# Storing pairs 1 and 2 of a pairwise product in two halves each

## The edit

The list of pieces is changed so that pairs 0, 1 and 2 each stand in it as two pieces of 8 fields; there are 19 pieces for 17. The loop on VectorE walks through the pieces of a pair instead of taking one piece for each. ScalarE's loop over the pieces issues 19 stores. The bytes stored are the same.

```diff
-PIECES = [(0, 0, HEAD_G), (0, HEAD_G, G)] + [(j, 0, G) for j in range(1, PAIRS)]
+PIECES = ([(j, g0, g0 + HEAD_G) for j in range(3) for g0 in (0, HEAD_G)]
+          + [(j, 0, G) for j in range(3, PAIRS)])
...
             multiply(1, 0, 0)
+            n = 2
             for q in (1, 2, 3):
                 dve.wait_ge(proj_ready, q + 1)
                 for k, j in enumerate(GROUPS[q]):
-                    multiply(j + 1, q, k)
+                    while n < len(PIECES) and PIECES[n][0] == j:
+                        multiply(n, q, k)
+                        n += 1
```

## The computation

```python
# inputs_A, inputs_B: (512, 32, 64) f32, W: (32, 64, 64) f32
proj = jnp.einsum('bfe,fde->bfd', inputs_A, W)
p = proj[:, :, None, :] * inputs_B[:, None, :, :]      # (512, 32, 32, 64)
return p.reshape(512, 32 * 32, 64)
```

## Where the time went without the edit

| | us |
|---|---|
| time, median of 3 (58.33 to 58.43) | 58.33 |
| the profiled execution's own time | 58.75 |
| its span on the slowest core | 57.0 |
| VectorE (DVE) busy | 35.4 |
| TensorE (PE) busy | 6.8 |

### Its profile

How to read it: one execution, slowest core, us unless ns; L and a number is a source line. 1 busy time by engine, 2 the same in 40 slices (tenths; PEclk the granted TensorE clock), 3 DMA queues, 4 the chain that set the end, 5 groups by cost and what they waited for, 6 DMA issues and landing times.

```text
span 57.0 us, 227 instructions; the slowest of 8 cores (56.4 to 57.0 us)
## 1 busy us (share of the span) xinstructions
PE 6.8 (12%) x80; PEld 6.2 (11%) x80; DVE 35.4 (62%) x17; POOL 1.7 (3%) x5
## 2 busy tenths in 40 slices
PE   0030060089980000000000000000000000000000
PEld 0020050089970000000000000000000000000000
DVE  0008089999999999999999999999910000000000
POOL 1000000900000000000000000000000000000000
DMA  0789988599999999999999999999999999999970
GB/s 0 215 254 225 243 312 335 233 385 437 403 357 334 362 380 334 374 351 357 339 345 345 368 357 362 368 339 351 362 322 374 368 351 368 345 339 345 362 276 6
DMA packets 2880, 18.35 MB, mean 322 GB/s; under 512 B 320, under 2 KB 320, under 8 KB 960
## 3 DMA queue, kind: packets, MB, share of 16 engines
q10 hardware_dynamic: 2448, 16.78, 82.3%
q1 hardware_dynamic: 432, 1.57, 10.3%
HBM read 1.57 MB, written 16.78 MB: 322 GB/s over the span
## 4 chain that ended last, share of the span: by engine, by line
DVE 56%; DMA 11%; DVEq 4%; SPq 1%; issue 0%
DVE products_sb L135 56%; DMA inputs_sb<-middle 11%; DVEq L50 4%; SPq L78 1%
## 5 line engine op out<-in xcount | busy, mean ns | idle before, releaser
L135 DVE TENSOR_TENSOR products_sb<-ps_proj,inputs_sb 128x2048 f32<-128x2048 f32 (+1 forms) x17 | 35.4, 2157 | 6.1 <-PE ps_proj L105 4.3
L121 PE MATMUL ps_proj<-inputs_sb,a_twice 64*128 64x64 f32 x48 | 5.4, 419 | 3.3 <-POOL a_twice L94 3.3
L121 PEld LDWEIGHTS ps_proj<-inputs_sb,a_twice 64*128 64x128 f32 x48 | 5.2, 328 | 3.5 <-POOL a_twice L94 3.5
L105 PE MATMUL ps_proj<-inputs_sb 64*64 64x64 f32 x32 | 1.4, 325 | 6.8 <-DMA inputs_sb<-head 3.7
L105 PEld LDWEIGHTS ps_proj<-inputs_sb 64*64 64x64 f32 x32 | 1.0, 213 | 7.0 <-DMA inputs_sb<-head 3.7
L94 POOL COPY a_twice<-inputs_sb 128x1536 f32<-128x1536 f32 x1 | 1.5, 1462 | 9.6 <-DMA inputs_sb<-far 9.6
L160 POOL MEMSET const-float32-0.0<- 128x1 f32 x1 | 0.1, 98 | 0.2 <-issue 0.2
L160 POOL MEMSET const-bfloat16-1.0<- 128x1 bf16 x1 | 0.1, 101 | 0.0
L160 POOL MEMSET const-uint8-127<- 128x1 uint8 x1 | 0.1, 101 | 0.0
L160 POOL MEMSET const-float32-1.0<- 128x1 f32 x1 | 0.1, 98 | 0.0
## 6 DMA issues: line engine op xcount, KB each, us to landing
products<-products_sb ACTq DMA_DIRECT2D x15, 1024.0 KB, 9.9
products<-products_sb ACTq DMA_DIRECT2D x2, 512.0 KB, 4.8
inputs_sb<-far SPq DMA_DIRECT2D x1, 768.0 KB, 8.4
inputs_sb<-middle SPq DMA_DIRECT2D x1, 448.0 KB, 6.1
inputs_sb<-head SPq DMA_DIRECT2D x1, 320.0 KB, 2.9
```

Of the source, the lines that this page charges most:

```text
L105: last = nc.tensor.matmul(ps_proj[half * ROWS:(half + 1) * ROWS, q, h, k * E:(k + 1) * E], aw[rows, 0:ROWS], aw[rows, ROWS:AW], start=True ...
L121: last = nc.tensor.matmul(ps_proj[:, q, h, k * E:(k + 1) * E], a_twice[rows, j - DOUBLED, :, :].rearrange("p o r -> p (o r)"), aw_sb[rows, ...
L135: nc.vector.tensor_tensor(products[:, a:z].rearrange("p (h g e) -> p h g e", h=2, e=E), proj.to_broadcast(shape), b.to_broadcast(shape), A ...
```

## Expected

The stream of stores was taken to set the end, so only DMA time lost early could be won: a lead of 0.34 us, nearer 0.7 at a steady rate, taken as 0.38, giving 57.95 us, range 57.55 to 58.40.

## Timing with the edit

Slower: a run takes 0.58% more time than it did.

| | kernel before, us | changed kernel, us | ratio, 95% interval |
|---|---|---|---|
| first comparison, 6 executions each | 58.41 (58.33 to 58.60) | 58.74 (58.72 to 58.91) | 1.0058 [1.0037, 1.0079] |
| again, 17 and 12 executions | 58.62 (58.47 to 59.08) | 58.86 (58.61 to 59.19) | 1.0026 [0.9996, 1.0057] |

The first comparison has a loss of 0.33 us; the second has less and reaches no difference. A gain is out in both. The changed kernel's profiled execution took 58.72 us and its slowest core's span is 56.9 us. That of the kernel before (58.75 us, span 57.0) lies above all six of its timed executions, so the two spans can't be compared to a tenth.

A forecast was written before the change was run, and what follows sets the result against it.

The forecast's parts named there:

- the stores set the end: Stream of stores in 20 to 30 us: DMA share 1.01 at 353 GB/s, VectorE finished by 41.48 us.
- a hole of the store queue stood near 11 us: Store queue, 10.5 to 11.5 us: shares 0.48 and 0.12, blamed on the wait for pair 1's whole product.
- the fear that VectorE, late with pair 3, would leave the queue dry near 16 us: Queue dry from 15.7 to 16.4 us; with extra stores and VectorE's delay outweighs the lead, 58.55 us; slower given 0.15.
- One price: VectorE, pairs 1 and 2: two halves take 2.44 us against about 2.21 a pair, 0.47 us of delay.
- the lead of 0.12 MB: Stores out at 16.4 us: at most 3.15 MB changed against about 3.03 MB before, 0.34 us at 353 GB/s.
- The hole's 0.70 us: Store queue, 10.5 to 11.5 us: idle time summed from the two shares, not all of it gain.
- three whole pairs by 16.4 us: Changed kernel's stores: at most three pairs, 3.15 MB, out by 16.4 us, as pair 3 is not yet there.

## Review

### Why the prediction was wrong

It forecast 57.95 us, a gain of 0.38, with a range of 57.55 to 58.40; the changed kernel took 58.74 beside 58.41, and 58.86 beside 58.62 in the second comparison.

What held: the stores set the end (354 GB/s at a share of 1.01 in 20 to 45 us, VectorE done by 42 us, while stores went on beyond 54); a hole of the store queue stood near 11 us, and its cause was the wait for the whole product of pair 1; the halves closed it, with shares of 0.96 to 1.04 on all eight cores in 9.5 to 12.5 us; and the fear that VectorE, late with pair 3, would leave the queue dry near 16 us was not borne out, as the share in 12.5 to 16 us is 1.02 to 1.05 on all eight.

One price was put too high. Two half products for a whole one were to make VectorE 0.23 us later for each of pairs 1 and 2, 0.47 in all. That set the duration of a half (1.22 us, which overlaps the next) against the busy time per whole product (2.21 us). VectorE's run of products took 34.32 us for 34.19, only 0.13 more. This error went against the change, so it is not why the gain failed to come.

The step that failed is the lead of 0.12 MB, 0.34 us, that the changed kernel was to have at 16.4 us and keep. Measured from 9.5 us on, about where the two kernels' stores begin to differ, and as the mean of the eight cores, the lead was 26 KB, 0.07 us, at 16 us and 53 KB, 0.15 us, at 20 us, and the time shows none at the end. The forecast lead rested on two readings. The hole's 0.70 us came from the slowest core alone; over the eight cores it is 0.40 us. And it was seen that the kernel before owed part of its rate to the time behind the hole, but the changed kernel was given three whole pairs by 16.4 us without asking what rate its queue would keep without the hole. It fell to 367 GB/s in 12.5 to 16 us, where the kernel before ran at 395.

The main cause of the measured outcome is that the kernel before already got the hole's idle time back. Its stores ran at 395 GB/s in 12.5 to 16 us, behind a mean hole of 0.40 us, and at 354 from 20 us on. Without the hole the fast stretch comes earlier and is over sooner: the changed kernel ran at 404 GB/s in 9.5 to 12.5 us and then at 367.

That the filled hole is worth nothing, and that no other cost of the change hides a gain, is shown by opening the hole again in the changed kernel. With one more half product of VectorE ahead of pair 1, written to a buffer that nothing reads, the mean hole was (1.015 - 0.848) x 3 = 0.50 us, the rate behind it 394 GB/s again, and the time that of the kernel before (ratio 0.9996 [0.9969, 1.0022]), though every product from pair 1 on came 1.13 us later and the halves and the two further stores were still there.

What is given back has a limit. In the kernel before, the same half product left a mean idle time of 1.43 us and took 0.83 us more [0.60, 1.06]; three of them left 3.68 us and took 3.29 more [3.00, 3.58]. So some 0.4 to 0.7 us of idle time cost nothing and the rest is lost, and the hole of 0.40 us lies within the free part. The rates give a like size: about 415 GB/s for about 4 us behind a wide hole is 244 KB, or 0.69 us, more than 354 GB/s would bring.

Where the small loss of 0.15 to 0.33 us comes from isn't settled. It isn't the two further stores (halving pairs 12 and 13 instead took 0.9996 [0.9961, 1.0031] of the time before, storing pairs 1 and 2 in halves that were made whole 0.9984 [0.9957, 1.0010]), and not VectorE's further work (made in halves and stored whole 0.9990 [0.9959, 1.0020]). It is seen only where the hole is filled. The mean span of the eight cores agrees with a loss: in the second comparison it is 56.61 us for 56.41, over 12 and 17 executions. The traces have the rate in 20 to 45 us at 353.1 and 352.2 GB/s for 354.0, over 25 us a shortfall of 23 to 45 KB, or 0.06 to 0.13 us, which takes back a part of the lead at 20 us; one profile of each can't show more.

### What to carry to other kernels

Before idle time of a saturated queue is counted as a gain, look at the rate behind it: if it lies above the steady rate for some time, the idle time is partly or wholly repaid, and the bytes at a later common time tell what is left. Read a hole on every core, not on the slowest one alone: here its hole was nearly twice the mean. To see whether an idle time costs anything, widen it first: that is one spare instruction, and it shows where the loss begins. And price a split instruction by the distance of the starts, not by its duration: here halves of 1.22 us started 1.13 us apart.

### What the runs showed of the hardware that was not expected

Behind a mean idle time of 0.4 us the stores of the eight cores ran at 395 GB/s in 12.5 to 16 us, behind 1.4 us at 415, and at about 354 from 20 us on. With pairs 1 and 2 stored in halves it was 394 and 395 GB/s behind holes of 0.5 and 0.4 us. Behind 3.7 us the burst was no longer than behind 1.4. It looks as if about 0.24 MB per core could be taken in ahead of the memory and then had to be worked off; that is an estimate from these rates, and where these bytes stand no run here shows.

The burst does not follow a core's own hole. Core 7 of the kernel before had no hole, and yet ran at 414 and 396 GB/s in the two stretches, beside core 6, which had one; core 0, with a share of 0.98, ran at 404 and 386. In the changed kernel, where no core has a wide hole, the mean of the second stretch is 367. So it looks as if the idle time of other cores counts too; of which ones, no run here shows. Within an execution the spans of cores 0 and 1, 2 and 3, 4 and 5, 6 and 7 move against one another: over 63 executions of the kernel before on three chips, their correlations about each chip's mean are -0.10, -0.41, -0.29 and -0.31, while all other pairs of cores have 0.00 in the mean, from -0.23 to 0.17; so cores 0 and 1 do not stand out, and the other three do. The Trainium skill, "HBM Reference", section "Specifications (TRN2)", has the two cores of a domain share its bandwidth, about 358 GB/s for each, and about 425 for a core that streams alone. The steady 354 GB/s of all cores agrees with the first figure. The burst does not: with one more half product ahead of pair 1 all eight cores ran at 405 to 424 GB/s in 12.5 to 16 us of their own spans, both cores of every pair, so that over a few us the share is no limit. That speaks against the burst being bandwidth that the neighbour left unused, unless the spans of a pair are far apart in time, which no trace shows. A core streaming without its neighbour wasn't run here.

The slowest core sets the time, and in the kernel before it lies 0.5 us above the mean of the eight (56.9 for 56.4 us). The time of the kernel before moved from 58.33 to 59.09 us between executions, and its median was 58.94 on the chip where the hole was opened again, so that a difference of 0.2 us needs comparisons on one chip.
